# Edge-attention graph layer: two in-order instruction streams, ScalarE and VectorE, are reordered

## What was changed

ScalarE: the second Exp of group g-1 moves ahead of the first Exp of group g, and the copy of the transposed selection matrices moves from behind Square to ahead of it. VectorE: both halves of the Mish products of group g-1 move ahead of the clamp of group g, and the message moves from between the two halves to behind the building of the selection matrices. No instruction is added or removed.

```diff
 # ScalarE, slot(i, g)
-                    if i.exists:
-                        act.wait_ge(z_done, i.count(GROUPS, g + 1))
-                        act.activation(e_buf[:, par, :, 0:cols], z_ps[:, par, :, 0:cols], ACT.Exp).then_inc(exp_done, 1)
-
                     j, h = behind(i, g, 1)
                     if j.exists:
                         act.wait_ge(ln_done, j.count(GROUPS, h + 1))
...
                                            scale=-1.0).then_inc(r_done, 1)
 
                     if i.exists:
-                        act.wait_ge(cut_done, i.count(GROUPS, g + 1))
-                        act.activation(e_buf[:, par, :, 0:cols], e_buf[:, par, :, 0:cols], ACT.Square,
-                                       bias=1.0).then_inc(sq_done, 1)
+                        act.wait_ge(z_done, i.count(GROUPS, g + 1))
+                        act.activation(e_buf[:, par, :, 0:cols], z_ps[:, par, :, 0:cols], ACT.Exp).then_inc(exp_done, 1)
 
                     j, h = behind(i, g, -2)
                     if j.exists:
                         act.wait_ge(selT_tr, j.count(GROUPS, h + 1))
                         w = width(h) * P
                         act.activation(selT[:, par, 0:w], selT_ps[:, 0:w], ACT.Copy).then_inc(selT_done, 1)
+
+                    if i.exists:
+                        act.wait_ge(cut_done, i.count(GROUPS, g + 1))
+                        act.activation(e_buf[:, par, :, 0:cols], e_buf[:, par, :, 0:cols], ACT.Square,
+                                       bias=1.0).then_inc(sq_done, 1)
 # VectorE, slot(i, g)
-                    if i.exists:
-                        dve.wait_ge(exp_done, i.count(GROUPS, g + 1))
-                        dve.tensor_scalar(e_buf[:, par, :, 0:cols], e_buf[:, par, :, 0:cols], E_MAX, None,
-                                          ALU.min).then_inc(cut_done, 1)
-
                     j, h = behind(i, g, 1)
                     if j.exists:
                         mish(j, h, 1 - par, 0)
...
-                    j, h = behind(i, g, 9)
-                    if j.exists:
-                        dve.wait_ge(p_done, j.count(1, 1))
...
-                            [P, width(h), HEADS, HD]), ALU.mult).then_inc(msg_done, 1)
-
                     if g == 1 and fourth.exists:
                         refine_b(fourth.count(1))
 
                     j, h = behind(i, g, 1)
                     if j.exists:
                         mish(j, h, 1 - par, 1)
+
+                    if i.exists:
+                        dve.wait_ge(exp_done, i.count(GROUPS, g + 1))
+                        dve.tensor_scalar(e_buf[:, par, :, 0:cols], e_buf[:, par, :, 0:cols], E_MAX, None,
+                                          ALU.min).then_inc(cut_done, 1)
...
                         last.then_inc(sel_done, 1)
+
+                    j, h = behind(i, g, 9)
+                    if j.exists:
+                        dve.wait_ge(p_done, j.count(1, 1))
...
+                            [P, width(h), HEADS, HD]), ALU.mult).then_inc(msg_done, 1)
```

More of the change, by code:

```diff
@@ L1133, in slot @@
                         scale_rows(fourth.buf, fourth.count(1))
-                    j, h = behind(i, g, 9)
-                    if j.exists:
-                        dve.wait_ge(p_done, j.count(1, 1))
-                        held = s_buf[:, j.buf, h:TILES:GROUPS, :]
-                        sent = held[:, :, 0:D].rearrange("p j (h c) -> p j h c", h=HEADS)
-                        dve.tensor_tensor(sent, sent, held[:, :, D:ROW][:, :, :, None].broadcast_to(
-                            [P, width(h), HEADS, HD]), ALU.mult).then_inc(msg_done, 1)
                     if g == 1 and fourth.exists:
@@ L1177, in slot @@
                         last.then_inc(sel_done, 1)
+                    j, h = behind(i, g, 9)
+                    if j.exists:
+                        dve.wait_ge(p_done, j.count(1, 1))
+                        held = s_buf[:, j.buf, h:TILES:GROUPS, :]
+                        sent = held[:, :, 0:D].rearrange("p j (h c) -> p j h c", h=HEADS)
+                        dve.tensor_tensor(sent, sent, held[:, :, D:ROW][:, :, :, None].broadcast_to(
+                            [P, width(h), HEADS, HD]), ALU.mult).then_inc(msg_done, 1)
                     if g == 1 and third.exists:
```

## The computation

```python
sent = jnp.einsum('ed,dhk->ehk', nodes[senders], Wi) + bi
recv = jnp.einsum('ed,dhk->ehk', nodes[receivers], Wj) + bj
x = mish(sent + recv)                     # x * tanh(softplus(x))
logits = jnp.einsum('ehk,k->eh', x, a_w) + a_b
maxs = jax.ops.segment_max(logits, receivers, num_segments=n)
unnorm = jnp.exp(logits - maxs[receivers])
denom = jax.ops.segment_sum(unnorm, receivers, num_segments=n)
messages = sent * (unnorm / denom[receivers])[:, :, None]
out = jax.ops.segment_sum(messages, receivers, num_segments=n)
...
x = _layernorm(x + out)
```

## Baseline

| | before |
|---|---|
| median of three runs | 2603.74 us (2598.84 to 2605.14) |
| profiled execution | 2602.37 us |
| its span | 2600.7 us |
| TensorE matmul busy | 2334.9 us (90%) |
| VectorE busy | 2154.5 us (83%) |
| ScalarE busy | 1969.1 us (76%) |
| GpSimd busy | 1875.1 us (72%) |
| gathers from 700 to 2500 us | 1241 (15 make a window) |
| first Exp of a three-tile group, one window apart | starts at 1499.92 and 1521.00 us |

### Profiler output for the unedited kernel

One profiled execution on the slowest core, in us unless ns is written; L12 is line 12 of the kernel. 1 busy time (PEld: TensorE's weight loads), 2 busy tenths in 40 slices (PEclk: granted clock), 3 DMA queues, 4 the chain that ended last, 5 costly groups with the idle time before them and its releaser, 6 DMA issues.

```text
span 2600.7 us, 61105 instructions
## 1 busy us (share of the span) xinstructions
PE 2334.9 (90%) x17807; PEld 1762.2 (68%) x17807; DVE 2154.5 (83%) x5603; ACT 1969.1 (76%) x3301; POOL 1875.1 (72%) x1829
## 2 busy tenths in 40 slices
PE   3996899999999999999999999999999999999997
PEld 2775667676667666767677667666766676667775
DVE  4876788888888888888888888888888888888887
ACT  1444888888888887878887788787877888888884
POOL 2656777777777777777777777777777777777770
PEclk8998999999999999999999999999999999999999
DMA  6886444443434433333343333333333433343431
GB/s 178 290 294 209 119 120 120 120 120 117 120 119 117 120 117 115 117 112 115 117 118 112 115 116 116 114 116 116 115 109 116 117 115 116 117 118 113 124 111 31
DMA packets 167573, 330.18 MB, mean 127 GB/s; under 512 B 46331, under 2 KB 92001, under 8 KB 167378
## 3 DMA queue, kind: packets, MB, share of 16 engines
q0 software_dynamic: 90208, 252.28, 32.2%
q1 hardware_dynamic: 77202, 76.35, 9.8%
HBM read 273.42 MB, written 56.64 MB: 127 GB/s over the span
## 4 chain that ended last, share of the span: by engine, by line
PE 45%; DVE 23%; issue 20%; ACT 7%; DMA 2%; POOL 2%; DVEq 1%; POOLq 0%; SPq 0%; ACTq 0%
PE pm L951 13%; DVE h_buf L1112 10%; PE z_ps L888 10%; PE z_ps L891 9%; ACT e_buf L749 6%; PE pm L903 4%; PE pm L924 4%; DVE s_buf L1140 3%; PE z_ps L848 2%; DVE sel L1175 2%; POOL s_buf L657 2%; DVE y_buf L1101 2%; DMA received_rows<-rhl 1%; DVE e_buf L1122 1%; DVE y L1181 1%
## 5 line engine op out<-in xcount | busy, mean ns | idle before, releaser
L657 POOL DMA_INDIRECT s_buf<-sent_rows,src_i x1605 | 1756.0, 1094 | 559.6 <-issue 437.9
L951 PE MATMUL pm<-s_buf,sel 128*128 128x264 f32 x3210 | 807.0, 394 | 2.1 <-DVE y L1181 2.1
L749 ACT ACTIVATE e_buf<-z_ps 128x1024 f32<-128x1024 f32 (+1 forms) x428 | 415.4, 971 | 372.4 <-PE z_ps L891 366.7
L888 PE MATMUL z_ps<-ident,s_buf 128*128 128x128 f32 x3210 | 513.7, 280 | 194.7 <-DVE h_buf L1112 182.7
L951 PEld LDWEIGHTS pm<-s_buf,sel 128*128 128x128 f32 x3210 | 578.8, 191 | 93.0 <-issue 3.5
L888 PEld LDWEIGHTS z_ps<-ident,s_buf 128*128 128x128 f32 x3210 | 382.8, 142 | 372.9 <-DVE h_buf L1112 287.2
L1122 DVE TENSOR_SCALAR e_buf<-e_buf 128x1024 f32<-128x1024 f32 (+1 forms) x428 | 315.6, 737 | 359.2 <-ACT e_buf L749 243.1
L891 PE MATMUL z_ps<-selT,r_buf 128*128 128x512 f32 (+1 forms) x1712 | 593.2, 428 | 0.0
L1112 DVE SCALAR_TENSOR_TENSOR h_buf<-e_buf,z_ps 128x512 f32<-128x512 f32 (+1 forms) x856 | 549.3, 642 | 0.1
L1140 DVE TENSOR_TENSOR s_buf<-s_buf 128x1024 f32<-128x1024 f32 (+1 forms) x428 | 490.6, 1146 | 0.0
L761 ACT ACTIVATE e_buf<-e_buf 128x1024 f32<-128x1024 f32 (+1 forms) x428 | 427.0, 998 | 64.6 <-DVE e_buf L1122 59.2
(11 more groups left out here) (107 smaller groups left out, 1446.3 us busy)
## 6 DMA issues: line engine op xcount, KB each, us to landing
r_buf<-received_rows SPq DMA_DIRECT2D x107, 256.0 KB
s_buf<-sent_rows,src_i POOLq DMA_INDIRECT x1605
received_rows<-rhl POOLq DMA_DIRECT2D x98, 256.0 KB, 3.2
x_buf<-in_x_dram SPq DMA_DIRECT2D x106, 128.0 KB, 2.5
out_dram<-y_buf SPq DMA_DIRECT2D x106, 128.0 KB, 2.0
sent_rows<-sr POOLq DMA_DIRECT2D x98, 128.0 KB, 3.0
xt<-in_x_dram SPq DMA_DIRECT2D x97, 128.0 KB, 3.4
sel<-dst_padded POOLq DMA_DIRECT2D x3, 781.5 KB, 6.0
```

What stands on the lines that cost most here:

```text
L657: pool.indirect_dma_start(out=s_buf[:, k, t, 0:D], out_offset=None, in_=s_dram, in_offset=bass.IndirectOffsetOnAxis(ap=src_i[:, k, t:t + 1 ...
L749: act.activation(e_buf[:, par, :, 0:cols], z_ps[:, par, :, 0:cols], ACT.Exp).then_inc(exp_done, 1)
L888: pe.matmul(z_ps[:, par, hf, t * P:(t + 1) * P], s_buf[:, k, g + GROUPS * t, f], ident[:, :], is_transpose=True, start=t == 0, stop=False)
L951: last = pe.matmul(acc_ps, sel[:, j.buf, t, :], s_buf[:, j.buf, t, :], start=t == 0, stop=h == GROUPS - 1 and t + GROUPS >= TILES)
```

## On the chip

Run time stayed within half a per cent, up by 0.38%.

The changed kernel takes 2610.92 us (median of nine runs, 2606.91 to 2617.79) against 2600.93 us before (nine runs, 2598.84 to 2605.14): a ratio of 1.0038, 95% interval 1.0027 to 1.005. It is slower by 0.4%, and not faster by 1.3% as forecast.

The account below looks back on a forecast made before the run. The ring of ScalarE and VectorE was to bound the edge stage: 20.1 us a window plus 0.7 us of lateness, 20.8 against 21.1 us, times 107 windows a 32 us gain, giving 2570 us, range 2525 to 2630 us.

Parts of the forecast that it names:

- the sum: Per edge-stage window: ring slots plus 0.9 us of small ScalarE pieces, 20.1 us; with 0.7 us of lateness, 20.8 us.
- the wait of TensorE for the second Mish product: Edge stage, TensorE before the transposes into z_ps in two of four slots: 142.4 us in 1800 us, should nearly vanish.
- the serial ring of Exp, clamp, Square, Ln and second Exp: ScalarE and VectorE pieces following each other in every edge-stage slot: 5.0 us with four tiles, about 4.2 with three.
- the forecast gain of 0.3 us a window: Edge-stage window of 20.8 us against 21.1 us in the window shown; times 107 windows, 32 us.
- the 0.7 us of lateness from VectorE's long slot: VectorE's 5.2 us slot, from the clamp on, outlasts the ring's three-tile slot and delays the next clamp by 0.7 us.
- The 21.1 us that the sum was compared with: Length of the one edge-stage window shown in the timeline before the change.
- GpSimd allows it: it waited 104.9 us for buffers, 1.3 us per window: Edge stage: GpSimd has enough reserve for the shorter window, judged by its waits for buffers, 1.3 us per window.
- The rival named in the prediction: VectorE's long slots and the ring do not overlap: about 21.6 us a window, 2655 us; slower by over 0.3%: 0.25.

## Afterwards

### Why the prediction was wrong

The prediction was 2570 us, a gain of 1.3%. The measured outcome, 2610.92 us against 2600.93, or 0.4% slower, comes from the gathers that GpSimd issues: the message (VectorE's scaling of the gathered rows, 1.15 us) holds them up, and at its new place it holds up more of them. Their mean length rose from 1094 to 1147 ns, 85 us over 1605 gathers, and GpSimd, which had had a little in reserve, became the limit: its wait for free buffers fell from 104.9 to 4.6 us in 1800 us, and it holds 50% of the chain of waits instead of 2%. With three of a window's fifteen gathers left out, the changed kernel took 2518.99 us, the kernel before 2583.51. With all gathers kept and the message moved to behind the clamp, the changed kernel took 2506.05 us. That 2610.92 us still lies within the range that was given, 2525 to 2630 us, is luck: the sum had no term for what set the time.

Point by point:

- That the wait of TensorE for the second Mish product would nearly vanish was right: 142.4 us became 21.9 us in the same stretch.
- That the serial ring of Exp, clamp, Square, Ln and second Exp would then set the pace, at about 20.8 us a window, was right in kind for a kernel that GpSimd does not hold. With the message moved behind the clamp, ahead of the selection matrices, the chain was VectorE and ScalarE. That kernel's 2506.05 us are 94.9 us under the kernel before (2600.93), or 0.9 us a window, so the forecast gain of 0.3 us a window was sized too small. Three of its four windows take 20.1 to 20.2 us: that is the sum of the ring without the 0.7 us of lateness from VectorE's long slot (20.1 us), and that estimate was too much. The 21.1 us that the sum was compared with is also what three of four windows take in the kernel before; the fourth takes 23.4 to 26.1 us, and the mean is 21.8 us.
- The step that failed is "GpSimd allows it: it waited 104.9 us for buffers, 1.3 us per window". It had two faults. First, the reserve was smaller than that: every gather has 0.30 us of issue time before it, and the 164 gathers whose idle time was booked to TensorE had that too. From 700 to 2500 us, 1241 gathers were busy for 1358.4 us, and 1241 x 0.30 us is 372 us, so 1800 - 1731 leaves 69 us, or 56 ns a gather. It was unevenly spread, too: from 1200 to 1800 us, of every four windows the longest had 2.0 to 2.9 us of it, two had 0.6 to 0.7 us, and one had less than 0.1 us. Second, the step took the length of a gather as fixed. It depends on what VectorE does while the gather runs, and the change moves the message. Gathers that start with more than 0.3 us of a message left were 153 from 700 to 2500 us before and 277 after. In the same stretch the mean gather rose from 1095 to 1153 ns, by 58 ns, which is the whole reserve.
- Which part of the change does it is shown by the parts. In the kernel before, with only the message moved behind the selection matrices, the gathers rose to 1160 ns, GpSimd held 59% of the chain, and the kernel took 2635.55 us. With the new order of ScalarE and of the Mish products but the message put back between the products, the gathers stood at 1055 ns and GpSimd waited 323.0 us, but the clamp and all behind it came late and the kernel took 2844.97 us. So the message had to leave its old place, and its new one was wrong because of GpSimd.
- The rival named in the prediction, that VectorE's long slots add up with the ring to 2655 us, is not what made it slower: the same VectorE work with fewer gathers ran in 2518.99 us.

The mechanism of the stretch can be read from single gathers. One that meets no message takes 0.94 to 0.95 us. One that starts 0.08 us into a message takes 1.95 us, one that starts 0.27 us into it 1.75 us, and both end 0.82 us after the message does, as all do that start with more than 0.3 us of it left (0.80 to 0.83 us): the gather stands until VectorE is through. The Trainium skill, "SBUF — State Buffer", section "SBUF: two separate sides", describes a pair of SBUF ports that GpSimd and certain VectorE operations (those in a 2-port mode and, against a GpSimd operation that reads SBUF, those with two SBUF inputs) take as an exclusive lock for a whole instruction, the loser blocking. For a gather that starts inside a message the trace agrees, with those 0.82 us; the other way round it does not show it, for the message that starts 0.16 us after a gather takes 1.22 us, and those with no gather running at their start take 1.20 to 1.22 us. What the runs do not settle is why the message behind the selection catches more gathers early than behind the clamp: where a gather starts depends on all engines at once, and the start times were only observed.

### What to carry to other kernels

Before an order change on VectorE, look also at an engine that waits for none of the pieces that are moved: if GpSimd issues DMAs nearly back to back, compute its reserve from start to start (length plus issue gap, times count, against the stretch), since idle time booked to another engine contains that gap too. A VectorE operation of over a microsecond between SBUF tensors was a cost to GpSimd here whose size depended on where it stood, so such an operation is worth trying at several places: in the new order, the same four messages a window gave 2506 us behind the clamp and 2611 us behind the selection matrices, where GpSimd was the limit. A third place, ahead of the clamp, gave 2845 us for another reason: it made the ring of ScalarE and VectorE longer. When a change ends near zero, see whether the chain has changed its engine: the gain may lie behind a second limit.

### What the runs showed of the hardware that I had not expected

- The reserve that a wait of 104.9 us suggested was used up by 58 ns on each gather. In the three kernels that GpSimd limits (the changed one, the one with copies in place of the message, and the kernel before with the message moved behind the selection matrices), span less the gathers' busy and idle time is 271.6, 269.3 and 267.9 us, so their time can be read off the gathers alone.
- One-input operations hold a gather too. With the message behind the clamp, 129 gathers from 700 to 2500 us start 0.20 to 0.33 us into a clamp of 0.68 us, an operation with one input; they take 1.17 to 1.30 us and end 0.80 to 0.83 us after it. The selection operations cost less: in the kernel before, gathers that start in their block take 0.99 us in the mean (at most 1.03 us, 1200 to 1800 us).
- A gather can be held at two points. In the changed kernel, from 700 to 2500 us, 645 gathers took 1.00 us or more; 563 of them end 0.80 to 0.83 us after a VectorE operation of more than 0.25 us, and 65 end 0.11 to 0.13 us after the clamp. With the message replaced by two one-input copies, a gather that started 0.17 us into the block of four selection operations took 1.75 us and ended 0.11 us after the second copy.
- No delay was seen from the Mish products, which read one input from PSUM: in the kernel before, from 1200 to 1800 us, the 27 gathers that start during one and not in a message take 0.95 us. In the changed kernel 17 of 84 such gathers take 1.02 to 1.30 us, and each ends 0.11 to 0.13 us after the clamp that follows the products.
